# A two-layer decoder kernel: expert blocks split by token tile at both ends, bias rows loaded to one partition, fill matmuls taken out, router logits of the second tile taken before the norm

## The chip, the cores and the metric

One Trainium2 chip, all 8 cores, each with a share of the batch and no exchange between them. The metric is the device time of the slowest core, in microseconds (us). Every core has the engines TensorE (PE, with its weight loads PEld), VectorE (DVE), ScalarE (ACT), GpSimd (POOL) and SyncE (SP, which here only issues DMAs).

## The reference

Input x is 32 x 64 x 128 (batch, tokens, features), float32, with a context of the same shape and a key mask. Every stage is `x = layernorm(x + f(x))`:

- A: linear attention with 16 heads of 8 features, `phi(x) = elu(x) + 1`, biases on q, k and v.
- B: causal cross attention to the context, with biases.
- C: mixture of experts: `gate = softmax(x @ gate_w + gate_b)`, the two highest of 4 routed experts, and 2 shared experts whose mean is added. Each expert is `relu(x @ w1 + b1) @ w2 + b2` with 128, 512 and 128 features.
- D: causal self attention with rotary embedding on q and k, biases on q, k, v and output.
- E: attention to the context with a relative position bias and the key mask.
- F: one expert with exact gelu, scaled by its softmax weight: `y = (gelu(x @ W1 + b1) @ W2 + b2) * softmax(x @ Wr.T)[:, 7]`.

## The kernel before

A core has 4 batch elements, that is 256 tokens: two tiles t of 128 tokens. Everything is float32, and semaphores and the order of each engine's queue are written by hand; each engine works its own list in order. The activations x are kept with tokens on partitions (`x_new`) for the norms, and turned on PE (`turn_x`) and copied by ACT (`take_xT`) to `xT` for the matmuls.

**Start.** SP issues `xT_0`, then waits for `s_row_zero` (POOL's memset of `row`, L1245, 128 partitions x 900), then issues the bias rows (L275) and the second part of `pack_a` (L276) with the q weights, masks and identity, and all other loads. ACT issues the k and v weights. PE runs START_FILL = 7 fill matmuls (`keep_busy`, L305: bf16, 512 columns, result unused), then the bias matmuls of k (L314) and v (L316), the products of k (L321) and v (L324), after `s_pa` the q product (L328), and the state (L337).

**Attention body**, once for each of B, D and E. Scores (L418) go to `ps_s`; DVE takes the row maximum (L987) and shifts (L1001), ACT exponentiates (L753), PE turns the probabilities (L432), ACT or DVE copies them (L772, L1007), PE attends (L459), DVE divides (L929, L931), PE turns the heads (L466), ACT copies them with the bias (L782), PE projects (L470), DVE norms (L936, L940, L951). `keep_busy` stands between `turn_probs` and `attend` and after the second `attend`. In B the order after that is `turn_heads(1)`, `open_out(1)`, `turn_x(1,0)`, `project_out(1)`, and then the experts' first blocks of tile 0.

**Experts C.** 24 blocks j of 128 hidden features (4 for each of 6 experts): `hidden` (L559, 256 columns, both tiles; L550 where it is one tile) to one of three banks, ACT's relu (L792) to a ring of 6, `output` (L575) of each tile to the expert's bank LAG = 3 blocks later. The first HALF_BLOCKS = 4 blocks are done tile by tile, so that tile 0 can begin while tile 1 is being normed. The last three blocks' outputs go to tile 0 and then tile 1. DVE computes the gate weights in ten small steps, then sums the experts with them (L1094). Then PE opens the rotary banks with bias matmuls (L400), turns x of both tiles, and makes the rotary projections (L383); DVE multiplies by cos and sin (L975) and sums (L982); ACT and POOL spread the keys by head (L745, L1231).

**End.** In E's tail the router logits of tile t are a matmul (`gate`, L536) of the normed and turned x. DVE takes the maximum and shifts (L1067, L1069), POOL computes exp as a power of e (L1206), DVE makes the weight (L1075 to L1079), scales and adds (L1129), norms, and the result is written.

## Time and profile before

| | |
|---|---|
| time, median of 3 runs | 91.07 us (90.71 to 91.18) |
| profiled execution, its own time | 90.18 us |
| its span, slowest core | 88.0 us (the cores: 87.2 to 88.0) |
| PE busy | 79.5 us, 90% of the span |
| PE weight loads (beside PE) | 58.8 us, 67% |
| DVE busy | 52.9 us, 60% |
| ACT busy | 47.8 us, 54% |
| POOL busy | 23.7 us, 27% |
| chain that ended last | PE 76%, DVE 11%, ACT 5%, issue 2%, POOL 2% |
| DMA | 6.73 MB, nearly all of it within the first 29 us |

The span runs from the first to the last instruction of a core; the time of the execution is 2.18 us longer. The chain that ended last says that PE is on the path three quarters of the time, but a part of it is work that no result needs (L305), and the rest of the path crosses DVE, ACT and POOL in the attention bodies and in the last 5 us.

### The profile page before, as it was taken

The numbers are of one execution on the slowest core, as the hardware profiler recorded it, in microseconds if no ns is written. First come the engines' busy times: TensorE is split into PE (matmuls) and PEld (weight loads), VectorE is DVE, ScalarE is ACT, GpSimd is POOL, SyncE is SP. The second block draws the span as 40 slices with busy tenths as digits, with TensorE's granted clock in tenths as the row PEclk, the third lists the DMA queues.
The fourth block names the chain that finished last, engine by engine and source line by source line (L and its number), as shares of the span: only waits on it lengthen the run. The fifth ranks groups of instructions, "written<-read, shape, count | busy, mean of one in ns | idle before, by whom it ended". The sixth has DMA issues, their size and how long they took to land.

```text
span 88.0 us, 1860 instructions; the slowest of 8 cores (87.2 to 88.0 us)
## 1 busy us (share of the span) xinstructions
PE 79.5 (90%) x692; PEld 58.8 (67%) x692; DVE 52.9 (60%) x162; ACT 47.8 (54%) x122; POOL 23.7 (27%) x32
## 2 busy tenths in 40 slices
PE   6999996999989999999999998999989899999900
PEld 2595463347959899999999985347852278778700
DVE  0205899798734049952102758697765998742870
ACT  4115076479345655646464226969754488554850
POOL 7401156000002695000000025995000000227810
PEclk9999999999999999999999999999999999999999
DMA  1789899999995000000000000000000000000002
GB/s 13 129 220 257 229 281 272 300 346 331 255 134 205 2 0 0 4 0 0 7 0 0 0 0 0 0 0 7 0 0 0 0 0 7 0 0 0 0 0 60
DMA packets 3049, 6.73 MB, mean 77 GB/s; under 512 B 353, under 2 KB 1633, under 8 KB 3042
## 3 DMA queue, kind: packets, MB, share of 16 engines
q1 hardware_dynamic: 2754, 6.44, 27.4%
q10 hardware_dynamic: 288, 0.20, 0.7%
q8 instruction: 5, 0.08, 0.4%
q14 instruction: 2, 0.02, 0.0%
HBM read 6.50 MB, written 0.13 MB: 75 GB/s over the span
## 4 chain that ended last, share of the span: by engine, by line
PE 76%; DVE 11%; ACT 5%; issue 2%; POOL 2%; ACTq 0%; POOLq 0%
PE ps_s L559 10%; PE ps_m L459 7%; PE ps_s L575 6%; PE ps_s L418 5%; PE ps_s L305 4%; PE ps_t L432 4%; PE ps_m L575 4%; PE ps_s L550 3%; PE ps_t L575 3%; DVE row_max L987 3%; PE ps_m L470 3%; PE ps_m L305 2%; POOL g_exp L1206 2%; DVE heads L931 2%; DVE shifted L1001 2%
## 5 line engine op out<-in xcount | busy, mean ns | idle before, releaser
L792 ACT ACTIVATE shifted<-ps_s,pc 128x256 f32<-128x256 f32 (+1 forms) x36 | 14.5, 426 | 11.4 <-PE ps_s L559 7.6
L1189 POOL TENSOR_TENSOR rstd<-var_eps,minus_half 128x1 f32<-128x1 f32 x7 | 4.1, 584 | 48.5 <-DVE var_eps L944 48.5
L559 PE MATMUL ps_s<-xT,w_ff 128*128 128x256 f32 x40 | 11.9, 380 | 0.0
L987 DVE TENSOR_REDUCE row_max<-ps_s 128x16 f32<-128x1024 f32 x6 | 7.3, 1220 | 1.8 <-PE ps_s L418 1.7
L575 PE MATMUL ps_s<-w_ff,shifted 128*128 128x128 f32 x48 | 8.0, 280 | 0.0
L1001 DVE TENSOR_TENSOR shifted<-ps_s,row_max 128x512 f32<-128x512 f32 x12 | 7.7, 685 | 0.2
L575 PEld LDWEIGHTS ps_s<-w_ff,shifted 128*128 128x128 f32 x48 | 7.4, 191 | 0.6
L753 ACT ACTIVATE probs<-shifted 128x512 f32<-128x512 f32 x9 | 5.5, 631 | 2.4 <-DVE shifted L1001 2.3
L559 PEld LDWEIGHTS ps_s<-xT,w_ff 128*128 128x128 f32 x40 | 6.1, 192 | 0.0
L432 PE MATMUL ps_t<-pa,probs 128*128 128x128 f32 x36 | 5.7, 281 | 0.2
L432 PEld LDWEIGHTS ps_t<-pa,probs 128*128 128x128 f32 x36 | 4.0, 140 | 2.3 <-ACT probs L753 1.9
L550 PE MATMUL ps_s<-xT,w_ff 128*128 128x128 f32 x32 | 5.4, 291 | 0.1
L418 PE MATMUL ps_s<-k_heads_B,qT 64*64 64x512 f32 x32 | 4.8, 610 | 0.7 <-ACT qT L737 0.4
L1240 POOL TENSOR_TENSOR rel_keys<-rel,key_neg 128x1024 f32<-128x1024 f32 x2 | 4.7, 2358 | 1.7 <-DMA rel<-in_rel_table 1.7
L575 PEld LDWEIGHTS ps_m<-w_ff,shifted 128*128 128x128 f32 x32 | 4.8, 191 | 0.4
L575 PE MATMUL ps_m<-w_ff,shifted 128*128 128x128 f32 x32 | 4.9, 274 | 0.0
L305 PE MATMUL ps_s<-nothing 128*128 128x512 bf16 x10 | 4.0, 554 | 0.9 <-POOL nothing L1244 0.9
L550 PEld LDWEIGHTS ps_s<-xT,w_ff 128*128 128x128 f32 x32 | 4.2, 191 | 0.6 <-ACT shifted L792 0.4
L575 PE MATMUL ps_t<-w_ff,shifted 128*128 128x128 f32 x32 | 4.5, 280 | 0.1
L575 PEld LDWEIGHTS ps_t<-w_ff,shifted 128*128 128x128 f32 x32 | 4.1, 191 | 0.3 <-ACT shifted L792 0.3
L1094 DVE SCALAR_TENSOR_TENSOR y_C<-ps_m,g_weights,y_C 128x128 f32<-128x128 f32 x4 | 1.2, 347 | 4.5 <-PE ps_m L575 4.5
L772 ACT COPY probsT<-ps_t 128x512 f32<-128x512 f32 x6 | 3.5, 587 | 0.7 <-PE ps_t L432 0.4
(185 smaller groups left out, 165.3 us busy)
## 6 DMA issues: line engine op xcount, KB each, us to landing
w_ff<-in_w_experts SPq DMA_DIRECT2D x7, 512.0 KB, 12.9
pc<-in_pack_c SPq DMA_DIRECT2D x1, 605.0 KB, 10.8
rel<-in_rel_table SPq DMA_DIRECT2D x2, 256.0 KB, 17.1
b<-in_b_rows SPq DMA_DIRECT2D x1, 448.0 KB, 17.3
pb<-in_pack_b SPq DMA_DIRECT2D x1, 289.5 KB, 5.4
pa<-in_pack_a SPq DMA_DIRECT2D x1, 204.5 KB, 4.9
pb<-in_pack_b SPq DMA_DIRECT2D x1, 128.5 KB, 4.8
xT<-in_xT SPq DMA_DIRECT2D x1, 128.0 KB, 3.0
```

Of the source, the lines that this page charges most:

```text
L305: pe.matmul(bank_[:], nothing[:].broadcast_to([P, P]), nothing[:].broadcast_to([P, 512]), start=True, stop=True)
L418: mm = pe.matmul(ps_s[t][half][batch(b), :], q[rows_, batch(b)], k_heads[lay.name][rows_, t * BT + b, :, :], start=False, stop=True, skip_ ...
L432: mm = pe.transpose(ps_t[half][:, i * P:(i + 1) * P], probs[:, t, first:first + 2, :], ident)
L459: mm = pe.matmul(ps_m[t][batch(b), i * 2 * HV:(i + 1) * 2 * HV], probsT[:, t, i, batch(b)], v_heads[lay.name][:, t * BT + b, i, :], start= ...
L550: pe.matmul(h_bank[j % 3][:, tok(t)], w1(expert(f, 0), j), xT[:, 1 + 3 * f, tok(t)], start=True, stop=True).then_inc(s_mm1, 1)
L559: pe.matmul(h_bank[j % 3][:, 0:N], w1(e, j % FB), xT[:, 1 + 3 * f, :], start=True, stop=True)\
L575: pe.matmul(acc_bank[group][t][:, t * D:(t + 1) * D], h[:, (f * C_BLOCKS + j) % RING, tok(t)], w2(e, j % FB), start=first and t == 0 and g ...
L753: act.activation(probs[:, t, some, :], shifted[:, t, some, :], ACT.Exp, scale=HD**-0.5 if lay is not LAYER_E else 1.0).then_inc(s_exp, 1)
L792: act.activation(h[:, k % RING, some], h_bank[j % 3][:, some], ACT.Relu if f == 0 else ACT.Gelu, bias=W("C_b1" if f == 0 else "F_b1")[:, j ...
L987: dve.tensor_reduce(row_max[:, t, :], ps_s_tile[t][:].rearrange("p (h k) -> p h k", k=S), AX.X, ALU.max)\
L1001: dve.tensor_tensor(shifted[:, t, some, :], ps_s[t][half][:].rearrange("p (h k) -> p h k", k=S), row_max[:, t, some].unsqueeze(2).broadcas ...
L1240: pool.tensor_tensor(rel_keys[:, t, :, :], rel[:], key_neg[:, t, :].unsqueeze(1).broadcast_to([P, H, S]), ALU.add)\
```

## The change

Six things, in order of the program.

1. `row` becomes one partition, its memset and SP's wait for it are gone, and every matmul with a bias row contracts over one partition. The second load of `pack_a` is split: first the q weights and q bias (`s_pa_q`, waited for by the q product), then the rest (`s_pa`). START_FILL is 6. The bias matmuls of v follow the products of v, and DVE makes `phi_k` ahead of the copy of v.
2. In the attention bodies all `keep_busy` calls around `turn_probs` and after `attend` are gone (those between E's scores stay). In D's tail `centre_gate` (4 matmul instructions) stands in the place of one.
3. In B's tail `turn_x(1,0)` comes ahead of `turn_heads(1)`, DVE norms tile 0 before it divides the heads of tile 1, ACT copies xT of tile 0 before the heads, and `project_out(1)` stands behind the first two hidden blocks.
4. The first 8 blocks of C (APART) are done tile by tile with outputs 3 blocks behind, and the last 4 blocks as well, tile 0 wholly before tile 1. ACT's `deviation(2,0)` (Ln and Exp for the norm of tile 0) stands between the relus 21 and 22 of tile 1. DVE adds the shared experts before the gate's steps.
5. Behind the experts: `turn_x(2,0)` first, the rotary bias matmuls spread between the projections; the first pair of projections (keys of tile 0) gets its bias on DVE, in two instructions instead of one; the rotary sums follow their products at once, but `rope_sum(1,1)` stands behind the row maximum of D's tile 0. POOL waits for `s_rope_q` before it spreads E's keys.
6. At the end: the logits of tile 1 are made from the sum ahead of the norm (`open_turned_sum`, `turned_sum`, ACT's `take_turned_sum`, `gate_raw` with centred weights), and scaled with `rstd` when they are shifted. `turn_x(4,1)` stands before outputs 1 to 3 of tile 0.

The diff, cut to its core:

```diff
-HALF_BLOCKS = 4
-START_FILL = 7
+APART = 2 * F // P
+START_FILL = 6
+TOGETHER = C_BLOCKS - FB
@@ sync
-            sp.wait_ge(s_row_zero, 1)
-            sp.dma_start(row[0:1, :], rows).then_inc(s_rows, 16)
-            sp.dma_start(pa[:, FIRST_A:], pack_a[:, FIRST_A:]).then_inc(s_pa, 16)
+            sp.dma_start(row[:], rows).then_inc(s_rows, 16)
+            sp.dma_start(pa[:, FIRST_A:SECOND_A], pack_a[:, FIRST_A:SECOND_A]).then_inc(s_pa_q, 16)
+            sp.dma_start(pa[:, SECOND_A:], pack_a[:, SECOND_A:]).then_inc(s_pa, 16)
@@ tensor: attention_body
-                if lay is not LAYER_E:
-                    keep_busy(ps_m[0], 2 if lay is LAYER_B else 3)
                 turn_probs(lay, 0, 0)
-                keep_busy(ps_m[1], 1)
                 turn_probs(lay, 0, 1)
-                keep_busy(ps_m[1], 1)
                 attend(lay, 0, 0)
...
-                    keep_busy(ps_t[0], 1)
+                    centre_gate()
+                elif lay is LAYER_B:
+                    turn_x(1, 0)
                 else:
-                    keep_busy(ps_t[0], 2 if lay is LAYER_B else 1)
-                if lay is LAYER_E:
                     open_last(0)
                 turn_heads(lay, 1)
                 open_out(lay, 1)
+                if lay is LAYER_B:
+                    first_tile_C()
+                    return
+                if lay is LAYER_E:
+                    open_turned_sum()
...
+            def turned_sum():
+                pe.matmul(ps_s[1][1][:, 0:P], W("E_wo"), headsT[:, 1, :], start=False, stop=True)\
+                    .then_inc(s_turned_sum_mm, 1)
+            def gate_raw():
+                pe.wait_ge(s_turned_sum, 1)
+                pe.matmul(logits_F[1], turned_y[:], gate_centred[:], start=True, stop=True).then_inc(s_gate_mm, 1)
+            def first_tile_C():
+                for j in range(APART):
+                    if j >= LAG:
+                        output(0, j - LAG, 0)
+                    hidden_half(0, j, 0)
+                    if j == 1:
+                        project_out(LAYER_B, 1)
+                    if j == 5:
+                        gate(0, 0)
+                turn_x(1, 1)
+                for j in range(APART - LAG, APART):
+                    output(0, j, 0)
+            def feed_forward_C():
...
+                for j in range(TOGETHER, TOGETHER + LAG):
+                    hidden_half(0, j, 0)
                     for t in range(T):
                         output(0, j - LAG, t)
+                hidden_half(0, C_BLOCKS - 1, 0)
+                for j in range(TOGETHER, C_BLOCKS):
+                    output(0, j, 0)
+                for j in range(TOGETHER, C_BLOCKS):
+                    hidden_half(0, j, 1)
+                    if j == C_BLOCKS - 2:
+                        output(0, TOGETHER, 1)
+                for j in range(TOGETHER + 1, C_BLOCKS):
+                    output(0, j, 1)
+            def first_tile_F():
+                for j in range(3):
+                    hidden_half(1, j, 0)
+                    if j == 1:
+                        gate_raw()
+                output(1, 0, 0)
+                hidden_half(1, 3, 0)
+                turn_x(4, 1)
+                open_last(1)
+                for j in range(1, F_BLOCKS):
+                    output(1, j, 0)
@@ tensor: behind the experts
-            open_rotated(0, 0)
+            turn_x(2, 0)
             open_rotated(0, 1)
+            project_rotated(0, 0)
+            project_rotated(0, 1)
             open_rotated(1, 0)
-            turn_x(2, 0)
+            turn_x(2, 1)
             open_rotated(1, 1)
-            project_rotated(0, 0)
-            turn_x(2, 1)
-            project_rotated(0, 1)
             project_rotated(1, 0)
             project_rotated(1, 1)
@@ scalar
+                for t in range(T):
+                    for j in range(TOGETHER, C_BLOCKS):
+                        if t and j == TOGETHER + 2:
+                            deviation(2, 0)
+                        activate(0, j, t=t)
@@ vector: attention_body
+                    if lay is LAYER_D and t == 0:
+                        rope_sum(1, 1)
...
+                if lay is LAYER_B:
+                    normalize(n, 0, y_sum[0])
+                    divide_heads(1, lay)
...
@@ gpsimd
-            pool.memset(row[:], 0.0).then_inc(s_row_zero, 1)
+            pool.memset(minus_mean[:], -1.0 / D).then_inc(s_minus_mean, 1)
+            pool.wait_ge(s_rope_q, T)
             mask_keys("E", slice(0, HH))
```

## Rows read from the trace of the kernel before

**Rows 1.** Spans and granted clock of two cores: core, span, clock.
```profile
core 2: 88.0 us, clock 0.990
core 7: 88.0 us, clock 1.000
```

**Rows 2.** B's stretch, core 2: all (PE PEld DVE ACT POOL, clock), then L305 alone.
```profile
18.80:26.20 7.40, 6.87 (x94) 5.48 (x95) 5.32 (x12) 4.62 (x12) 0.00 (x0) 1.00 1.01 293
...
18.80:26.20 7.40, 1.14 (x3) 0.31 (x4) 1.00 1.01 293
```

**Rows 3.** Timeline of the start, core 2: start, us, engine, line, operation, idle before.
```profile
0.75 0.85 POOL L1245 MEMSET row<- 128x900 f32 x1
1.63 0.29 SPq L275 DMA_DIRECT2D row<-in_rows  x1
4.18 0.55 PEld L314 LDWEIGHTS ps_t<-row 128*128 128x128 f32 x4 [1.04 <-DMA row<-in_rows]
```

**Rows 4.** Timeline of the start, core 7.
```profile
0.88 3.17 PE L305 MATMUL ps_s<-nothing 128*128 128x512 bf16 x7 [0.88 <-POOL nothing L1244]
3.84 1.06 PE L314 MATMUL ps_t<-row 128*128 128x128 f32 x4
7.66 0.52 PE L337 MATMUL ps_s<-v_ones,phi_k 64*128 64x144 f32 x4 [0.37 <-DVE phi_k L882]
```

**Rows 5.** Timeline of B's body, core 2, around the fill matmuls.
```profile
19.50 1.24 ACT L772 COPY probsT<-ps_t 128x512 f32<-128x512 f32 x2
20.26 1.08 PEld L459 LDWEIGHTS ps_m<-v_heads_B,probsT 128*64 128x64 f32 x32 [0.32 <-ACT probsT L772]
```

**Rows 6.** Timeline, core 2, from B's last heads to the first expert blocks.
```profile
24.49 0.26 DVE L929 RECIPROCAL den_inv<-ps_m 128x16 f32<-128x16 f32 x1 [0.54 <-PE ps_m L459]
24.99 0.40 DVE L951 TENSOR_SCALAR x_new<-ps_m,mean_var,rstd 128x128 f32<-128x128 f32 x1
26.24 0.90 PE L550 MATMUL ps_s<-xT,w_ff 128*128 128x128 f32 x6
```

**Rows 7.** Timeline, core 2, ACT within the expert blocks.
```profile
29.52 1.31 ACT L792 ACTIVATE shifted<-ps_s,pc 128x128 f32<-128x128 f32 x4 [0.59 <-PE ps_s L550]
31.95 0.20 ACT L832 ACTIVATE g_exp<-g_shifted 128x8 f32<-128x8 f32 x1
```

**Rows 8.** Chain that ended last, core 2: start, us, engine, tile, line.
```profile
37.02 0.44 PE ps_m L575 x4
37.46 0.43 PE ps_s L559 x2
...
47.56 1.78 PE ps_t L575 x16
```

**Rows 9.** Timeline, core 2, behind the experts.
```profile
50.26 0.35 DVE L951 TENSOR_SCALAR x_new<-y_C,mean_var,rstd 128x128 f32<-128x128 f32 x1
51.35 0.71 PE L383 MATMUL ps_m<-xT,pc 128*128 128x128 f32 x4
52.10 0.42 DVE L975 TENSOR_TENSOR rotating<-ps_m,pc 128x256 f32<-128x256 f32 x1 [0.19 <-PE ps_m L383]
52.88 1.28 ACT L745 ACTIVATE k_heads_D<-qkT,pa 128x128 f32<-128x128 f32 x4 [0.29 <-DVE qkT L982]
54.52 1.19 PE L418 MATMUL ps_s<-k_heads_D,qkT 64*64 64x512 f32 x8 [0.28 <-DVE qkT L982]
55.74 1.23 DVE L987 TENSOR_REDUCE row_max<-ps_s 128x16 f32<-128x1024 f32 x1 [0.88 <-PE ps_s L418]
```

**Rows 10.** Timeline of the end, core 2.
```profile
79.31 1.65 POOL L1206 TENSOR_TENSOR g_exp<-base_e,g_shifted 128x8 f32<-128x8 f32 x1
81.82 1.65 POOL L1206 TENSOR_TENSOR g_exp<-base_e,g_shifted 128x8 f32<-128x8 f32 x1 [0.85 <-DVE g_sum L1075]
82.38 1.11 PE L575 MATMUL ps_t<-w_ff,shifted 128*128 128x128 f32 x8
84.14 0.35 DVE L1129 SCALAR_TENSOR_TENSOR y_F<-ps_t,g_probs,x_new 128x128 f32<-128x128 f32 x1
```

More of the change, by code:

```diff
@@ L521, in attention_body @@
                 else:
-                    if lay is LAYER_E:
-                        gate(1, 0)
-                    first_tile(0 if lay is LAYER_B else 1)
-                    if lay is LAYER_E:
-                        gate(1, 1)
+                    turned_sum()
+                    gate(1, 0)
+                    first_tile_F()
             def gate(f, t):
@@ new lines, in feed_forward_C @@
+            def feed_forward_C():
+                for j in range(APART):
+                    if j >= LAG:
+                        output(0, j - LAG, 1)
+                    hidden_half(0, j, 1)
+                    if j == 2:
+                        gate(0, 1)
+                for j in range(APART, TOGETHER):
+                    hidden(j)
+                    for t in range(T):
+                        if t or j - LAG >= APART:
+                            output(0, j - LAG, t)
+                for j in range(TOGETHER, TOGETHER + LAG):
+                    hidden_half(0, j, 0)
@@ new lines, in feed_forward_C, with feed_forward_F @@
+                for j in range(TOGETHER + 1, C_BLOCKS):
[11 more added lines that the diff above has]
+                    output(1, j, 0)
+            def feed_forward_F():
+                for j in range(F_BLOCKS):
+                    hidden_half(1, j, 1)
+                for j in range(F_BLOCKS):
+                    output(1, j, 1)
@@ L812, in attention_body @@
                     deviation(lay.norm + 1, 0)
-                take_headsT(lay, 1)
-                take_xT(lay.norm + 1, 0)
+                if lay is LAYER_B:
+                    take_xT(1, 0)
+                    take_headsT(lay, 1)
+                else:
+                    if following:
+                        take_centred()
+                    take_headsT(lay, 1)
+                    take_xT(lay.norm + 1, 0)
                 if following:
@@ L817, in attention_body @@
                     take_q(following, 0)
+                    deviation(lay.norm + 1, 1)
                 else:
+                    if lay is LAYER_E:
+                        take_turned_sum()
                     act.wait_ge(s_pc, 16)
-                    for j in range(3):
+                    for j in range(APART if lay is LAYER_B else F_BLOCKS):
                         activate(lay is LAYER_E, j, t=0)
-                if following:
-                    deviation(lay.norm + 1, 1)
-                if not following:
-                    activate(lay is LAYER_E, 3, t=0)
                 take_xT(lay.norm + 1, 1)
@@ L875, in lin_features @@
             def lin_features():
+                for t in range(T):
+                    dve.wait_ge(s_lin_exp, t + 1)
+                    dve.scalar_tensor_tensor(phi_k[:, t, :], exp_k[:, t, :], 1.0, relu_k[:, t, :], ALU.min, ALU.add)\
+                        .then_inc(s_phi_k, 1)
                 dve.wait_ge(s_lin_kv, T + 1)
@@ L879, in lin_features @@
                     .then_inc(s_v_lin, 1)
-                for t in range(T):
-                    dve.wait_ge(s_lin_exp, t + 1)
-                    dve.scalar_tensor_tensor(phi_k[:, t, :], exp_k[:, t, :], 1.0, relu_k[:, t, :], ALU.min, ALU.add)\
-                        .then_inc(s_phi_k, 1)
             def lin_queries():
@@ L1097, in feed_forward_C @@
             def feed_forward_C():
-                for step in range(2, GATE_STEPS):
-                    gate_step(step)
                 shared_bias()
@@ L1102, in feed_forward_C @@
                     start_sum_C(t)
+                dve.wait_ge(s_mm2[T - 1], SHARED)
+                for t in range(T):
+                    add_sum_C(t, 1, acc_bank[0][t][:, t * D:(t + 1) * D], 1.0 / NS)
+                for step in range(2, GATE_STEPS):
+                    gate_step(step)
                 dve.wait_ge(s_gate, GATE_STEPS)
```

208 lines of the change are left out of this document (115 added, 93 removed).

## The prediction

> **What bounds the kernel now.** First the spans of all cores: all eight lie between 87.2 and 88.0 us, so no single core is disturbed, and the sum has to hold for core 2 and core 7 alike [rows 1]. Then the chain that ended last: PE is on it for 76%. In the expert blocks this is plain: outputs and hidden alternate, 0.44 and 0.43 us, with no gap, and the last outputs take 1.78 us in one piece [rows 8]. Nothing but fewer or better overlapped PE instructions helps there. Everywhere else the chain's PE pieces have to be read with the timeline beside them, since PE works its list in order and the chain view follows PE whenever PE was busy, also with fill matmuls. Last come the timelines around each edit: at the start a load and the fills end last, in the bodies ACT and DVE, behind the experts the path norm, turn, projection, keys, scores, and at the end POOL's two powers.
>
> **1. The start.** SP issues the bias rows at 1.63, when POOL's memset of 0.85 us is done; on core 2 PE sat 1.04 us until the rows were there, at 4.18 [rows 3]. Without the memset the issue follows SP's first DMA at about 1.1, so 0.5 us earlier, as does every load behind it. On core 7 the rows were there sooner and the seven fills ended last: 3.17 us, so 0.43 apiece, and the bias matmuls began at 3.84 [rows 4]; six fills end 0.43 earlier. The bias matmuls of v (4 instructions) are behind the products of k now. On core 7 they ran at 0.21 apiece (1.06 us for 4 with the pipeline's tail [rows 4]); so k's products end up to 0.43 + 0.85 = 1.3 us earlier. But the state (L337, at 7.66 [rows 4]) needs v as well, and the same 16 matmuls stand ahead of v's end as before: it gains the fill, 0.43, and some 0.15 from DVE's order, since `phi_k` is made while PE still works on v and only v's copy is behind it. I take 0.55. Bounds: 0.2 (the k and v weights, which no edit makes earlier, end last) and 0.9 (core 2, where the rows' 0.5 and the end of the wait for the second load add up). The second load being two adds one DMA issue, 0.3 to 0.4 us of SP's queue [rows 3], for all loads behind; the 0.5 us of the memset cover it. That contraction over one partition costs what it costs over 128 has no row; most such matmuls lie beside waits, so I take 0, with 0.2 either way.
>
> **2. The fills in the bodies.** B loses 6, D 6 (one of them for `centre_gate`), E 3. In the stretch of B's body three of them were 1.14 us busy in the records [rows 2], but one steps only 0.22 us of PE. The chain view has two or three in each body. I don't count them: B's first `attend` started at 20.26 after 0.32 us of waiting for ACT's copy of probabilities, and ACT was copying without a pause from 19.50 to 20.74 [rows 5]. So ACT is late there, and a fill less gives 0.1 us, the distance between the end of ACT's first copy (20.12) and `attend`. Twice, for B and D, because in E the row maximum of tile 1 is late: 0.2 in total. Bounds 0 and 1.3 (six on the path by 0.22). `centre_gate`'s four instructions fit in the wait for the heads.
>
> **3. B's tail.** DVE norms tile 0 first, so the heads of tile 1 begin after it: 0.5 us later than 24.49. PE does `turn_x(1,0)` at 25.0, `turn_heads(1)` at 25.65, `open_out` 0.22, and the first hidden block at 25.98 instead of 26.24 [rows 6]: 0.26 gained. The norm of tile 1 comes 0.45 later; what would be late next is tile 1's first hidden block, but 8 blocks of tile 0 now stand ahead of it (at some 30.1), and xT is there by 30.0.
>
> **4. The expert blocks.** The PE work: 24 x (0.44 + 0.43) = 21.0 us [rows 8], the gates' 8 small instructions some 0.67, a turn and the projection 0.36, together 22.05. ACT needs 0.33 for a half block [rows 7] against PE's 0.44, so with outputs three blocks behind PE has no gap; before, blocks 0 to 3 had gaps, since 26.24 to 49.34 is 23.1 us. Now a new wait: between relus 21 and 22 of tile 1, ACT has `deviation(2,0)`. Counted from the end of tile 0's outputs: sum 0.35, statistics 0.5, Ln and Exp until 1.6, relu 22 until 1.95, relu 23 until 2.3, last output 2.54, where PE alone would need 8 x 0.22 = 1.76. So 0.78 is lost, and waiting behind it on ACT are the two relus, on PE the last outputs and all of D. End of outputs: 25.98 + 22.05 + 0.78 = 48.81 instead of 49.34. That Ln and Exp between relus need no table load I read from the gate's Exp of 0.20 us there [rows 7]; were it wrong, two loads of 1.3 us would follow.
>
> **5. Behind the experts.** Tile 0's x is normed before tile 1's outputs end, so `turn_x(2,0)` runs at once: projection at 48.81 + 0.67 = 49.5 instead of 51.35 [rows 9]. Of these 1.85 us most goes again. DVE does tile 0's two rotary products with bias (two of 0.3 instead of one of 0.42 [rows 9]) and the sum ahead of tile 1's norm, which ends at 48.81 + 2.6; tile 1's turn and ACT's copy end at + 3.3, and only then does ACT spread the keys of tile 0, 1.28 us [rows 9], until + 4.6. Scores of D at 53.45 instead of 54.52 [rows 9]: 1.07 gained in all since B's tail. Then `rope_sum(1,1)` stands behind the row maximum of 1.23 us and ahead of the first shift: 0.22 back. Net of parts 3 to 5: 0.85. Bounds 0.1 (ACT's keys and the wait for the norm of tile 1 are just as late as before) and 1.4. POOL's new wait holds E's keys until then, but they are not needed for another 9 us.
>
> **6. The end.** The second power waited for the logits of tile 1 and ran from 81.82; the first had ended at 80.96 [rows 10]. Logits from the sum are shifted by about 80.05, so the powers follow each other: 82.62, 0.85 us earlier. What is late next is PE: tile 1's outputs ended at 83.49 [rows 10]. `turn_x(4,1)` stands earlier, PE stalls 0.4 for the norm and has 0.35 more to do ahead, less one gate and with outputs 1 to 3 covering ACT's copy; I get hidden blocks at 80.8 instead of 81.1 and the end at 82.95. The weight is there at 83.3, the sum y_F at 83.35 instead of 84.14 [rows 10]: 0.8. Bounds 0.3 (PE late) and 0.9.
>
> **The sum:** 0.55 + 0.2 + 0.85 + 0.8 = 2.4 us. The profiled execution would go from 90.18 to 87.8, its span from 88.0 to 85.6. It lay 0.9 below the median of 91.07; from the median I get 88.7, 2.6% less.
>
> **Rivals.**
> - **Clock (slower).** The fills were PE's only work in some waits. At the start, after an idle engine, a fill of 512 columns took 0.43 us [rows 4], that is 1.2 GHz; in the bodies it steps 0.22, that is 2.4 GHz. If the waits left by missing fills let the clock fall in a body, its PE pieces on the chain double: from 20.3 to 25.9 they sum to some 4.3 us in B, the same in D. One such fall costs 4.3 and gives 88.7 + 4.3 = 93.0; a change of sign comes at a bit over half of one. Against it: without the 1.14 us of fills, PE is still busy for 5.7 of the 7.4 us of B's stretch [rows 2], and no new wait is over 1 us. The Trainium skill, "TensorE: Matmul & The Clock Gate", section "What's actually happening", says that the throttled state is the default and activity releases it, which speaks against taking fills out; the granted clock of 1.00 in that stretch [rows 2] has only been seen with them. 13%.
> - **Nothing behind the experts.** The deviation's stall and ACT's order take all of parts 3 to 5: 0.55 + 0.2 + 0.1 + 0.8 = 1.65, 89.4. For it: four hand-overs in a row, each estimated. 17%.
> - **Fills are on the path.** The chain view is right and all six count, 1.3 instead of 0.2: 87.6. Against it stands PE's wait before `attend` [rows 5]. 12%.
> - **It does not do what it says.** A table load in each of the two places of part 4, or POOL or SP late by a microsecond: 88.7 + 2.6 = 91.3, no change. 5%.
> - The forecast itself, 86.9 to 89.2 by its own bounds: 53%.
>
> **How the numbers follow.** The measurement of this kernel can tell some 0.5%, so 90.6 to 91.5 is no change. Faster: forecast, the second and the third rival, 82%; no change 5%; slower 13%. For 8 in 10 the range reaches from 87.0, past the case with fills on the path, to 90.5, past the case with nothing gained behind the experts; the clock's case stays out.
>
> **What would show each step.** Start: the bias matmuls at 3.5 on core 7, the state at 7.1. Fills: ACT's copies of probabilities still without a pause. B's tail: the first hidden block 0.25 earlier relative to B's last `attend`. Experts: no waits over 0.1 us on PE until the last four, there 0.8; scores of D 4.6 us behind the last output. End: the two powers back to back, and DVE's y_F released by its own weight, not by PE. Wrong it would be with a granted clock below 1.00 between 10 and 80 us, matmuls of 128 columns stepping by 0.21 instead of 0.11, or a table load among the relus.

## The result and the profile after

The changed kernel takes **95.02 us** (median of 5, 94.74 to 96.33), the kernel before 91.07 us (90.41 to 91.18): ratio 1.0448, interval 1.0399 to 1.0497. It is 4.5% slower, where 2.6% faster was forecast. Medians are over all executions; ratios leave out those in which one die ran over 1% longer than the other at a lower clock, or which took over 1.5% more than the kernel's shortest. The execution profiled took 94.87 us with a span of 93.1.

The spans are the first thing to read. Before, all eight lay within 0.8 us. After, the view of the cores has this (core, span, mean granted clock):

```profile
core 0: 92.4 us, clock 0.970
...
core 2: 87.7 us, clock 0.992
...
core 4: 93.1 us, clock 0.963
core 5: 91.5 us, clock 1.000
...
core 7: 88.0 us, clock 0.979
```

Three cores run at 87.7 to 88.1, no slower than before [rows 1], and five at 91.1 to 93.1. All cores run the same instructions, so what differs is not the list of work. Cores 1 and 5 are 3 us longer at a mean clock of 1.000, so there is more to it than what the clock column says. On the page of core 4 (busy time by engine, then the granted clock in 40 slices):

```profile
PE 83.6 (90%) x694; PEld 61.8 (66%) x696; DVE 52.7 (57%) x163; ACT 50.0 (54%) x132; POOL 23.1 (25%) x32
...
PEclk9999999999999999999999995559999999999999
```

Slices 25 to 27, from 56 to 62 us, are at half clock. PE's list cut to windows shows the edges (window and its length, PE busy with its instructions, granted clock, then two columns on the DMAs):

```profile
50.00:55.00 5.00, 4.67 (x32) 1.00 0.00 0
55.00:56.00 1.00, 0.87 (x5) 0.83 0.00 0
56.00:62.00 6.00, 6.00 (x36) 0.50 0.00 0
62.00:64.00 2.00, 1.93 (x15) 0.88 0.00 0
```

The granted level is 1.2 GHz there (the lower level, below) and 2.4 GHz on both sides (the upper level). In the timeline of the same stretch, the rotary projection behind the bias products (PE and its weight loads; start, us, engine, line, operation, idle before):

```profile
52.50 0.71 PE L422 MATMUL ps_s<-row 1*128 1x128 f32 x4
53.13 0.71 PE L399 MATMUL ps_m<-xT,pc 128*128 128x128 f32 x4
...
55.39 1.00 PE L422 MATMUL ps_s<-row 1*128 1x128 f32 x4
...
56.32 0.93 PEld L399 LDWEIGHTS ps_m<-xT,pc 128*128 128x128 f32 x4 [0.23 <-issue]
56.32 1.22 PE L399 MATMUL ps_m<-xT,pc 128*128 128x128 f32 x4
...
59.18 1.99 PE L440 MATMUL ps_s<-k_heads_D,qkT 64*64 64x512 f32 x8
```

L422 is the bias product, "1*128 1x128": it contracts over the one partition that the row now has. The first pair runs at the upper level, and tile 1's pair, three microseconds later, is where the level falls. Scores of D come at 59.18; before, on core 2, at 54.52 [rows 9].

The second place is the start. First core 4, then core 7:

```profile
3.55 1.22 PE L326 MATMUL ps_t<-row 1*128 1x128 f32 x4
4.70 0.93 PEld L330 LDWEIGHTS ps_t<-pa,xT 128*128 128x128 f32 x4 [0.22 <-issue]
4.70 1.22 PE L330 MATMUL ps_t<-pa,xT 128*128 128x128 f32 x4
...
6.71 1.22 PE L336 MATMUL ps_s<-row 1*128 1x128 f32 x4
7.85 0.50 PEld L340 LDWEIGHTS ps_m<-xT,pa 128*128 128x128 f32 x2 [0.22 <-issue]
...
9.01 0.85 PE L349 MATMUL ps_s<-v_ones,phi_k 64*128 64x144 f32 x4
```
```profile
3.55 0.79 PE L326 MATMUL ps_t<-row 1*128 1x128 f32 x4
4.27 0.71 PE L330 MATMUL ps_t<-pa,xT 128*128 128x128 f32 x4
...
5.36 0.71 PE L336 MATMUL ps_s<-row 1*128 1x128 f32 x4
...
6.63 0.52 PE L349 MATMUL ps_s<-v_ones,phi_k 64*128 64x144 f32 x4
```

Same list, and the first bias product at 3.55 on both. Core 7 goes over to the upper level during it, so that its state products (L349) start at 6.63. Core 4 stays at half pace, 1.22 for four products in place of 0.71, until after the state at 9.01. Two things are visible here. PE pauses 0.22 us (0.1 at the upper level) when it goes from a product over one partition to one over 128 and back. And on core 4 the upper level has not come when the last of these products is done, although both cores run the same list; whether the products are the reason is what the experiments ask.

**A measure that separates the two places.** In a kernel the span of a core less the start of its state products (L349 here) is nearly the same on all cores that keep their clock. Before it is 80.2 to 80.4 on all eight, though their state products start anywhere from 6.87 to 7.74. So I split each span into the start (up to the state) and the rest, and call them that below.

| profiled execution | start of state, by core | the rest, by core |
|---|---|---|
| before | 6.87 to 7.74 | 80.24 to 80.40 |
| after, cores 2, 6, 7 | 7.04, 6.63, 6.63 | 80.66, 81.47, 81.37 |
| after, cores 1, 5 | 9.01, 9.29 | 82.09, 82.21 |
| after, cores 0, 3 | 9.08, 9.01 | 83.32, 83.29 |
| after, core 4 | 9.01 | 84.09 |

Core 2 is the only one that no clock event touches after its start: the reordering and the pauses together have made its rest 0.35 us longer. Cores 6 and 7 lose 0.8 to a dip in the expert blocks (below). Cores 1 and 5 are at the lower level beyond their state (the fills at 10.56 on core 5 still take 1.46 for three). Cores 0, 3 and 4 fall behind the experts as well.

### The profile page after: what moved, and what is told of

It is laid out like the page before. It is cut to its first block, busy times and chain, and to the rows that moved or that the text cites. A ratio compares the mean times of both kernels' runs of the same rounds, so it can differ in the third digit from the quotient of the medians.

```text
span 93.1 us, 1891 instructions; the slowest of 8 cores (87.7 to 93.1 us)
## 1 busy us (share of the span) xinstructions
PE 83.6 (90%) x694; PEld 61.8 (66%) x696; DVE 52.7 (57%) x163; ACT 50.0 (54%) x132; POOL 23.1 (25%) x32
## 4 chain that ended last, share of the span: by engine, by line
PE 71%; DVE 16%; ACT 6%; issue 3%; POOL 2%; ACTq 0%; DVEq 0%; POOLq 0%
PE ps_s L592 7%; PE ps_s L440 7%; PE ps_s L617 6%; PE ps_s L601 6%; PE ps_s L317 4%; PE ps_t L617 4%; DVE row_max L1082 4%; PE ps_m L617 4%; PE ps_m L481 4%; DVE shifted L1096 2%; PE ps_t L454 2%; PE ps_m L492 2%; ACT probs L826 2%; PE ps_m L399 2%; PE ps_s L422 2%
## 5 line engine op out<-in xcount | busy, mean ns | idle before, releaser
L866 ACT ACTIVATE shifted<-ps_s,pc 128x128 f32<-128x128 f32 (+1 forms) x44 | 16.5, 395 | 10.5 <-PE ps_s L592 5.8
L592 PE MATMUL ps_s<-xT,w_ff 128*128 128x128 f32 x64 | 11.3, 279 | 0.0
L592 PEld LDWEIGHTS ps_s<-xT,w_ff 128*128 128x128 f32 x64 | 9.1, 192 | 0.2 <-ACT shifted L866 0.2
L617 PE MATMUL ps_s<-w_ff,shifted 128*128 128x128 f32 x48 | 8.7, 282 | 0.0
L601 PE MATMUL ps_s<-xT,w_ff 128*128 128x256 f32 x24 | 7.2, 381 | 0.0
L617 PE MATMUL ps_t<-w_ff,shifted 128*128 128x128 f32 x32 | 5.3, 292 | 0.3 <-ACT shifted L866 0.2
L1335 POOL TENSOR_TENSOR k_heads_B<-kT_E,pa 128x2048 f32<-128x2048 f32 x1 | 3.6, 3632 | 2.1 <-DVE qkT L1077 2.1
L601 PEld LDWEIGHTS ps_s<-xT,w_ff 128*128 128x128 f32 x24 | 3.6, 192 | 0.0
```

What stands on the lines that cost most here:

```text
L592: pe.matmul(h_bank[(mine - 1) % 3][:, tok(t)], w1(expert(f, j), j % FB), xT[:, 1 + 3 * f, tok(t)], start=True, stop=True).then_inc(s_mm1, 1)
L601: pe.matmul(h_bank[(step(0, j) - 1) % 3][:, 0:N], w1(e, j % FB), xT[:, 1, :], start=True, stop=True)\
L617: pe.matmul(acc_bank[group][t][:, t * D:(t + 1) * D], h[:, (f * C_BLOCKS + j) % RING, tok(t)], w2(e, j % FB), start=first and f == 0 and ( ...
L866: act.activation(h[:, k % RING, some], bank_[:, some], ACT.Relu if f == 0 else ACT.Gelu, bias=W("C_b1" if f == 0 else "F_b1")[:, j:j + 1]) ...
```

## The experiments

Ratios are against runs of the kernel before on the same chip.

**Is it the row?** The changed kernel with its rows zeroed (by VectorE) and used over 128 partitions. The zeroing comes with it, and the rows are loaded behind the two parts of the q load instead of ahead of them.

```diff
-        row = sb("row", [1, WIDTH_ROWS])
+        row = sb("row", [P, WIDTH_ROWS])
-            sp.dma_start(row[:], rows).then_inc(s_rows, 16)
...
+            sp.wait_ge(s_row_zero, 1)
+            sp.dma_start(row[0:1, :], rows).then_inc(s_rows, 16)
-  ... ones, b2[0:1, NS + NE, :] ...
+  ... ones, b2[:, NS + NE, :] ...
+            dve.memset(row[:], 0.0).then_inc(s_row_zero, 1)
```

> The changed kernel, but the bias rows lie in a tile of 128 partitions again (VectorE zeroes it at the start, the rows are loaded behind the two parts of the q load), and every bias matmul contracts over 128 partitions; still six fills at the start and none in the bodies. Theory 1 (one-partition matmuls are what hurts: they leave the clock at its lower level at the start and behind the experts, and PE pauses some 0.2 us each time it changes between them and full ones): all cores at the higher level by 6 us, no fall at 55 to 60 us, spans 85.5 to 87, time 88.5 to 90. Theory 2 (the missing fills are what hurts): as the changed kernel, 93 to 95 us, with several cores in the start at half speed until 11 us.

Measured: 92.03 us, ratio 1.019 (1.0153 to 1.0226), outside both ranges. Over half of the 4.5% is gone, and no core falls behind the experts any more. Two things spoil the reading. Cores 4 and 5 were at the lower level for a while in B's body (on core 4 the granted clock was 0.56, 0.50, 0.50 and 0.73 from 21 to 25 us), in a kernel without body fills and without one-partition products. That makes their rest 80.2 to 80.3, where five others have 79.2 to 79.4, and core 5 is the slowest; I come back to it below. (Core 2 has 80.1 at a clock of 1.00, with a wait of PE for ScalarE in the first expert blocks: the measure holds only where no wait differs.) And the rows came late, as on core 3, where PE stood idle 1.88 us and then ran nearly its whole start at half pace:

```profile
5.50 1.22 PE L327 MATMUL ps_t<-row 128*128 128x128 f32 x4 [1.88 <-DMA row<-in_rows]
```

So this run changed more than the row's shape, and the start stayed open.

**Is it too few fills at the start?**

```diff
-START_FILL = 6
+START_FILL = 8
```

> The changed kernel with eight fill matmuls at the start instead of six; the bias rows stay on one partition, no fills in the bodies. Theory 1 (one-partition matmuls): the start is still late on some cores, 92 to 95 us, the fall behind the experts stays. Theory 2 (missing fills at the start): every core is at the higher level by 6 us, the start costs at most 0.4 us more than on the changed kernel's good cores, and the time is 90 to 91.5 with the fall behind the experts still there on some cores.

Measured: 95.53 us, ratio 1.0583 (1.0537 to 1.0629), if anything slower. Four cores have their state at 9.86, the others at 7.14 to 7.70. Two more fills don't bring the level up in time. Core 7, one of the early ones, is at the lower level from 21 to 24 us, in B's body, as cores 4 and 5 were above.

**The row alone, in the kernel before.**

```diff
-        row = sb("row", [P, WIDTH_ROWS])
+        row = sb("row", [1, WIDTH_ROWS])
-            sp.wait_ge(s_row_zero, 1)
-            sp.dma_start(row[0:1, :], rows).then_inc(s_rows, 16)
+            sp.dma_start(row[:], rows).then_inc(s_rows, 16)
...
-  ... ones, b2[:, NS + NE, :] ...
+  ... ones, b2[0:1, NS + NE, :] ...
...
-            pool.memset(row[:], 0.0).then_inc(s_row_zero, 1)
```

> The kernel before with the one-partition rows alone: no memset, no wait for it, bias matmuls over one partition; seven fills at the start, all fills in the bodies, the old order. Theory 1 (one-partition matmuls): the rows and all loads are 0.5 us earlier, but some cores start at half speed until 11 us and each change of shape costs 0.2 us: 93 to 96 us. Theory 2 (missing fills): 90.5 us, the 0.5 us of the memset gained and nothing lost.

Measured: 93.9 us, ratio 1.0408 (1.0379 to 1.0436). This edit alone, with all fills and the old order in place, and with the rows loaded earlier, gives a loss nearly as large as the whole change. The state starts at 8.86 on seven cores (6.87 to 7.74 before), and the rest is 82.7 to 83.2 in place of 80.3. Seven have a stretch below 1.00 between 50 and 60 us (core 2: 0.54 from 53 to 56), where the rotary bias products run; the eighth, core 7, comes back late from its start instead.

**The missing fills alone, in the kernel before** (all 15 `keep_busy` calls' worth in the bodies of B, D and E taken out). This was the rival that I had given 13%.

```diff
-                if lay is not LAYER_E:
-                    keep_busy(ps_m[0], 2 if lay is LAYER_B else 3)
                 turn_probs(lay, 0, 0)
-                keep_busy(ps_m[1], 1)
                 turn_probs(lay, 0, 1)
-                keep_busy(ps_m[1], 1)
...
-                    keep_busy(ps_t[0], 1)
...
-                    keep_busy(ps_t[0], 2 if lay is LAYER_B else 1)
```

> The kernel before without the 15 fill matmuls of the attention bodies (those at the start, in the first stage and between the last layer's scores stay). Theory of the prediction (ScalarE is late there, a fill less gives 0.1 us twice): 90.9 us, granted clock 1.00 up to 83 us on all cores. Chain view (all six on the path): 89.8 us. Clock theory (the fills keep the clock up): a fall below 1.00 in a body on some cores, 93 to 95 us.

Measured: 90.91 us over ten executions, ratio 1.0008 (0.9965 to 1.0051). In the profiled one the granted clock is 1.00 on all cores from 12 to 84 us, and the rest is 80.02 to 80.11: 0.25 us less than before, too little for the median to show. That is not the whole story. In five of the ten executions one or two cores have a mean clock of 0.970 to 0.972 and spans of 89.0 to 90.9 us, and only one of these five is in the ratio. The kernel before has no core with such a mean in 31 executions on three chips, apart from one execution with two cores at 0.87. So without the fills the clock does fall at times. Where in the program it fell is not on record, and a loss that half of the executions don't have is not the one looked for.

**The new order without the one-partition row.** Rows over 128 partitions, zeroed by VectorE in two pieces, so that the 384 columns the start needs are loaded second in SP's list and the others later; seven fills at the start; the fills of the bodies in place, 13 of the 15 (`centre_gate` stands for one, and E has one less). This is the full-rows version from here on.

```diff
+            dve.memset(row[:, 0:EARLY], 0.0).then_inc(s_row_zero, 1)
+            dve.memset(row[:, EARLY:], 0.0).then_inc(s_row_zero, 1)
...
+            sp.wait_ge(s_row_zero, 1)
+            sp.dma_start(row[0:1, 0:EARLY], rows[:, 0:EARLY]).then_inc(s_rows, 16)
...
+            sp.wait_ge(s_row_zero, 2)
+            sp.dma_start(row[0:1, EARLY:], rows[:, EARLY:]).then_inc(s_rows_late, 16)
```

> The changed kernel with its bias rows over 128 partitions again and loaded early: VectorE zeroes the first 384 columns and SP loads them second, zeroes and loads the rest later; seven fills at the start and the fills of the attention bodies back. Order of the stages, split of the experts and end as in the changed kernel. Theory (one-partition matmuls and a start that lets PE wait are what cost the time): higher clock level everywhere, scores of the self attention at most as late as before, time 88.3 to 89.8, below the kernel before by 0.5 to 2 us. Rival (the order behind the experts and the split are themselves slower): 91 us or more at a clock of 1.00.

Measured: 89.44 us, ratio 0.9892 (0.9868 to 0.9917). The loss has become a gain of 1.1%. No core is touched:

```profile
core 0: 87.2 us, clock 1.000
...
core 4: 86.2 us, clock 0.998
```

The rest is 79.82 to 79.91 on all eight, so the order is worth 0.47 us behind the start, and the state starts at 6.25 to 7.38.

**The same without the fills of the bodies.**

```diff
-                    keep_busy(ps_m[0], 2 if lay is LAYER_B else 3)
...
-                    keep_busy(ps_t[0], 2)
```

> As the version of the changed kernel with 128-partition rows loaded early, seven start fills and body fills, but without the fills of the bodies. If ScalarE hides them: the same time within 0.3 us. If the fills keep the clock: falls to 0.5 for some 3 us in the first cross attention on some cores, and 1.5 to 3 us more.

Measured: 89.16 us, ratio 0.989 (0.9848 to 0.9933). The medians can't be told apart. The rest can: 79.19 to 79.34 against 79.82 to 79.91, so 13 fills cost 0.6 us with this order, and 15 cost 0.25 with the old one. The median misses it: in the profiled executions the slowest core's state started at 7.77 in this kernel and at 7.38 in the other. As to the clock, this kernel and the three reordered ones below that have no body fills either show no stretch below 1.00 from 12 to 84 us on any core, and no core has a mean below 0.986 in their 21 executions. Against that stand the falls in B's body on cores 4 and 5 of the first experiment (in each of its four executions one or two cores have a mean of 0.971 or 0.972), the one on core 7 of the second, and five of ten executions of the old order: all in kernels without body fills. So missing fills can let the clock fall, and what keeps it up in this kernel is not shown. They don't explain the loss: the kernel before with the row alone has it with all fills in place.

**One-partition products in one place at a time.** From the full-rows version: only the eight bias products of the start, or only the later ones (gates, rotary, bias of the last expert). The tile, its zeroing and its loads stay as they are.

```diff
-  pe.matmul(ps_t[t][:, 0:D], ones, R("bkv_lin")[:, 0:D], ...
+  pe.matmul(ps_t[t][:, 0:D], ones[0:1, :], R("bkv_lin")[0:1, 0:D], ...
...
-  R("D_b" + TURNED[i][kind]), ones, ...
+  R("D_b" + TURNED[i][kind])[0:1, :], ones[0:1, :], ...
```

> As the version with 128-partition rows loaded early and all fills, but the eight bias matmul instructions of the start (keys and values) contract over one partition of the same tile. Nothing else differs, loads and waits included. Theory 1 (one-partition matmuls don't hold the clock): several cores at half speed until 9 to 11 us, time 2 to 3.5 us above the version with full ones. Rival (load order and the missing fill did it): the same time plus 0.4 us for two changes of shape.

> As the version with 128-partition rows loaded early and all fills, but the bias matmuls behind the start (gates, rotary biases, last expert's bias) contract over one partition. Theory 1: each group between full matmuls costs about 0.2 to 0.4 us of PE, seven groups of which five are on the path, so 1 to 1.5 us, and on some cores the clock falls behind the experts, another 1.3 us. Rival (only the wait for the norm of tile 1 lets the clock fall): no difference in the falls, 0.5 us at most.

Measured: 92.78 us, ratio 1.0268 (1.025 to 1.0287), and 92.7 us, ratio 1.0263 (1.0219 to 1.0307). Each place alone costs nearly 4% against the full-rows version.

With the start's eight alone, seven cores have their state at 9.43 and one at 7.34. Core 0, of the seven:

```profile
3.98 1.22 PE L331 MATMUL ps_t<-row 1*128 1x128 f32 x4
...
9.43 0.85 PE L354 MATMUL ps_s<-v_ones,phi_k 64*128 64x144 f32 x4
```

The rest is 80.87 to 81.27 on those seven (still slow behind the state) and 79.86 on core 5, exactly that of the full-rows version.

With the later ones alone, the state starts at 6.29 to 7.63 as it should, and the rest has three values: 81.2 on cores 0, 4 and 6, which keep their clock; 82.8 to 82.9 on four; 83.84 on core 1. So without any fall these products cost 81.2 - 79.85 = 1.35 us, which I put down to the pauses: a step of the kind shown above takes 0.1 more at each change. A fall costs another 1.6 or 2.65. Another execution, of 92.87 us, has the same on core 1 (90.6 us at 0.960) and core 2 (90.3 at 0.968). Core 1 of the profiled one (windows of PE: busy, granted clock):

```profile
50.00:52.00 2.00, 1.92 (x14) 1.00 0.00 0
52.00:54.00 2.00, 1.88 (x8) 0.64 0.00 0
54.00:56.00 2.00, 2.00 (x9) 0.50 0.00 0
56.00:58.00 2.00, 2.00 (x9) 0.50 0.00 0
58.00:60.00 2.00, 2.00 (x26) 0.65 0.00 0
```

PE is busy for 1.92 and 1.88 of the two stretches of 2 us in which the level falls. The full-rows version has the same waits there, or longer ones (VectorE's norm of tile 1: 0.40 us against 0.20 here), and does not fall. What this kernel has there and the full-rows version has not are three groups of one-partition products; the level falls in the third, which starts at 52.38.

**Is it the bias, or any product over one partition?** In the full-rows version nothing but the seven fills, which feed nobody, is cut to one partition.

```diff
-                keep_busy(ps_s[1][1], START_FILL)
+                for _ in range(START_FILL):
+                    pe.matmul(ps_s[1][1][:], nothing[0:1, :].broadcast_to([1, P]),
+                              nothing[0:1, :].broadcast_to([1, 512]), start=True, stop=True)
```

> The full-rows version (89.44 us) with one edit: the seven filling products at the start contract over one partition of the zeroed tile in place of 128; every bias product stays at 128 partitions, as do the row loads. Theory (products over one partition leave TensorE at its lower level, whoever issues them): several cores run their start at the pace of 0.21 us for a 128-column product until 6 to 9 us or later, the state product of those comes at 8.5 to 9.5 us and not at 6.7 to 7.4, and the time is 91.5 to 92.8 us. Rival (what costs in the bias products is the pause at each change of shape alone, or the late rows): the fills have no product behind them that they delay by more than one such pause of 0.22 us, so the time is 89.4 to 89.7 us and the state products come as in the full-rows version.

Measured: 91.03 us, ratio 1.0079 (1.005 to 1.0107), by the two ratios 1.9% above the full-rows version. A little less than the 91.5 expected, and clear of the rival's 89.4 to 89.7. Core 4 with one-partition fills, then core 7 of the full-rows version:

```profile
0.88 3.16 PE L329 MATMUL ps_s<-nothing 1*128 1x512 bf16 x7 [0.88 <-POOL nothing L1371]
3.98 1.22 PE L333 MATMUL ps_t<-row 128*128 128x128 f32 x4
...
6.70 1.06 PE L343 MATMUL ps_s<-row 128*128 128x128 f32 x4
```
```profile
0.88 3.17 PE L322 MATMUL ps_s<-nothing 128*128 128x512 bf16 x7 [0.88 <-POOL nothing L1369]
3.84 0.97 PE L331 MATMUL ps_t<-row 128*128 128x128 f32 x4
4.64 0.61 PE L335 MATMUL ps_t<-pa,xT 128*128 128x128 f32 x4
```

The seven fills take the same time in both, 3.16 and 3.17 us, and PE looks equally busy. Yet with fills over 128 partitions the pace of the products shows the upper level from some point between 3.7 and 6 us on, and with fills over one partition only from 6.9 to 9.8, on all eight cores (state at 7.95 to 8.54 against 6.25 to 7.38). The rest, 79.93 to 80.26, is nearly that of the full-rows version. So it is the kind of product that decides here, not what it is for, what it waits for, or what its pauses cost (0.14 here: the bias products start at 3.98 in place of 3.84).

**Where the rest of the forecast went.** Two edits of the order without body fills: the rotary sum of tile (1,1) ahead of the row maximum of layer D again, and the deviation of tile (2,0) behind the last relu.

```diff
-                    if lay is LAYER_D and t == 0:
-                        rope_sum(1, 1)
...
+            rope_sum(1, 1)
             attention_body(LAYER_D)
```

> The full-rows version without body fills (89.16 us), with the rotary sum of tile (1,1) ahead of the first row maximum of layer D again, as in the kernel before. Theory (the part of the gain that was lost behind the experts is the wait of scores D of tile 1 for that sum): scores D of tile 1 come 2.3 us behind those of tile 0 in place of 2.66, and the time falls by 0.2 to 0.4 us, to 88.8 to 89.0. Rival (tile 0's own chain sets the end and tile 1 only follows): the row maximum of tile 0 comes 0.2 us later, and the time stays at 89.2 or rises to 89.4.

Measured: 88.88 us, ratio 0.9849 (0.9826 to 0.9872); the rest is 79.11 to 79.35, on the median core 0.1 less, with ranges that overlap. The mechanism is as expected (scores of tile 1 come 2.17 behind those of tile 0 in place of 2.66), the size a third. Without this edit the sum sits between the first row maximum and the first shift, and the second row maximum comes 2.70 later (VectorE, core 7, full rows without body fills):

```profile
55.64 1.22 DVE L1087 TENSOR_REDUCE row_max<-ps_s 128x16 f32<-128x1024 f32 x1 [0.87 <-PE ps_s L445]
56.78 0.28 DVE L1082 TENSOR_TENSOR qkT<-rotating 128x128 f32<-128x128 f32 x1
56.98 1.28 DVE L1101 TENSOR_TENSOR shifted<-ps_s,row_max 128x512 f32<-128x512 f32 x2
58.34 1.22 DVE L1087 TENSOR_REDUCE row_max<-ps_s 128x16 f32<-128x1024 f32 x1
```

With the sum ahead of it, VectorE does it in its own wait for the scores (0.87 above), and the second maximum comes 2.46 later (core 2):

```profile
55.51 1.23 DVE L1087 TENSOR_REDUCE row_max<-ps_s 128x16 f32<-128x1024 f32 x1
56.77 1.29 DVE L1101 TENSOR_TENSOR shifted<-ps_s,row_max 128x512 f32<-128x512 f32 x2
57.97 1.21 DVE L1087 TENSOR_REDUCE row_max<-ps_s 128x16 f32<-128x1024 f32 x1
```

```diff
-                        if t and j == TOGETHER + 2:
-                            deviation(2, 0)
...
+                deviation(2, 0)
```

> The full-rows version without body fills (89.16 us), with the deviation of tile (2,0) behind the last relu of tile 1 on ScalarE in place of between its fifth and sixth. Theory (it holds TensorE's outputs up by 0.6 to 0.8 us, which is what the early deviation pays for): the output phase of tile 1 loses its idle stretch, the last sum comes 0.6 to 0.8 us earlier, and scores D of tile 0 wait for the deviation's chain instead; the net is between 0.4 us gained and 0.2 lost, 88.8 to 89.4 us. Rival (the chain behind the deviation is as long as the outputs left): 0.3 to 0.8 us lost, 89.5 to 90.0 us.

Measured: 89.28 us, ratio 0.9895 (0.9865 to 0.9925). In the medians nothing; in the rest 0.35 us lost (79.51 to 79.71). PE's last outputs do run through, six in 1.11 us, but the norm of tile 0 comes 0.66 later, and the row maximum of D 8.68 behind the last sum of tile 0 in place of 8.42. The early deviation is right where the change has it.

> The full-rows version without body fills (89.16 us) with both edits: the rotary sum of tile (1,1) ahead of the first row maximum, and the deviation of tile (2,0) behind the last relu of tile 1. Theory: the gains add where they lie in different phases, 88.3 to 88.9 us. Rival (both go through the same stretch of VectorE behind the experts, so that the later deviation pushes the rotary sum into the row maximum's place): 89.2 to 89.8 us.

Measured: 89.1 us, ratio 0.9858 (0.9832 to 0.9883), the rest 79.36 to 79.49: outside both ranges, and 0.15 more than with neither edit, where -0.1 and +0.35 would give 0.25. By the rest the best version is the one with the rotary sum alone, **88.88 us, 1.5% below the kernel before**; the ratios of the last three and of full rows without body fills overlap.

## Why the prediction was wrong

**The step that failed** is a term put at nothing, in the last sentence of part 1: "That contraction over one partition costs what it costs over 128 has no row; most such matmuls lie beside waits, so I take 0, with 0.2 either way." The kernel before with that one edit is at 1.0408, and in the full-rows version the start's eight products alone cost 3.8% and the later ones 3.7% (1.0268 and 1.0263 against 0.9892). It was bounded by a guess about durations alone, when the row [rows 4] has such a product over 128 partitions only. The products over one partition cost in two ways: 1.35 us for the later ones without any fall, which the pauses account for, and the clock, which was not in the bounds at all.

On the core that set the time, in the profiled execution, 7.5 us lie between the forecast span of 85.6 and the 93.1 found:

| term | forecast | core 4 | difference |
|---|---|---|---|
| state products start | 7.1 | 9.01 | 1.9 |
| the rest: new order, no body fills, full rows | 78.5 | 79.25 | 0.75 |
| pauses (core 2 against that version) | 0 | 80.66 - 79.25 | 1.4 |
| lower level beyond the state (core 4 against core 2) | 0 | 84.09 - 80.66 | 3.4 |

**The clock rival** had the sign, and its size, 93.0 with 4.3 for one fall, came near by luck: a fall cost 0.9 to 1.0 us in B's body (first experiment) and 1.6 or 2.65 behind the experts, and the rest of the loss is the late start and the pauses. Its cause was wrong: it laid the fall to the missing fills, and the kernel before without them is at 1.0008. The diff's other line on PE, the shape of the bias products, I had weighed as a duration only. The argument against the rival (PE busy in 5.7 of 7.4 us) held in the medians but not in every execution, as the falls in kernels without body fills show. And busy time turned out not to be what tells: core 1 above fell while busy for over nine tenths.

**Part 1, the start.** On the cores that keep their clock it held: bias products at 3.55 (forecast 3.5), state at 6.63 to 7.04 (forecast 7.1). But what counts is the slowest core. In the versions with full rows loaded early the state starts anywhere from 6.25 to 7.89, before from 6.87 to 7.74 in the profiled execution. It moves with when PE goes to the upper level, and on some cores with when the rows arrive (core 0 of the full-rows version waits for them until 4.46, core 7 runs from 3.84). The 0.55 was a gain of a good core, not of the kernel.

**Part 2, the fills.** Taken as 0.2 with ends of 0 and 1.3; in the old order 0.25, in the new one 0.6. Right that they are not all on the path; what their absence does to the clock in some executions was left to the rival.

**Parts 3 to 5.** From the state products to the first hidden block the full-rows version takes 18.28 us on core 2, before 18.50: the 0.26 of B's tail is nearly there. The expert blocks went the wrong way: from the first hidden block to the last sum of layer C it was 23.28 before and 23.86 in the full-rows version, so 0.6 more where 0.27 less was forecast. That PE has no gap before the last four blocks held (on core 2 it is busy for 20.00 of the 20 us from 26 to 46). But it had none before either: 23.94 of 24 us from 26 to 50, so the gaps that the sum took out were hardly there. What was mis-sized is the length of PE's list, counted as 22.05 (24 x 0.87 is 20.9, not 21.0, so 21.9). From the first hidden block to the end of the outputs it took 23.1 before, and 23.82 in the full-rows version (25.62 to 49.44), which is 23.0 without the stall of 0.78. The deviation's stall itself was sized well, 2.62 from the last sum of tile 0 to that of tile 1 (forecast 2.54). On core 2 of the kernel after:

```profile
48.63 0.34 DVE L1037 TENSOR_SCALAR x_new<-y_C,mean_var,rstd 128x128 f32<-128x128 f32 x1 [0.66 <-ACT rstd L793]
48.91 0.75 PE L617 MATMUL ps_t<-w_ff,shifted 128*128 128x128 f32 x4 [0.25 <-ACT shifted L866]
...
49.70 0.71 PE L422 MATMUL ps_s<-row 1*128 1x128 f32 x4
...
50.33 0.71 PE L399 MATMUL ps_m<-xT,pc 128*128 128x128 f32 x4
```

The rotary projection is at 50.33 instead of 51.35 [rows 9], 0.7 of which comes from the earlier start of this core. In the full-rows version scores of D come 4.63 behind the last sum, before 5.00: 0.37 gained (forecast about 0.5). And scores of tile 1 come 2.66 behind those of tile 0, against 2.27 before: `rope_sum`, taken at "0.22 back", cost 0.24 between the two row maxima and 0.1 in the end.

**Part 6, the end.** Right in its size. From E's scores to the sum y_F: 17.49 before, 16.64 in the full-rows version, 0.85 less where 0.8 was forecast. The two powers follow each other, as core 2 of the kernel after shows in one row, but there its last sum waits 0.45 for PE, which I had named as next in line; in the full-rows version VectorE has no wait there.

```profile
79.46 3.26 POOL L1319 TENSOR_TENSOR g_exp<-base_e,g_shifted 128x8 f32<-128x8 f32 x2
...
82.61 1.11 PE L617 MATMUL ps_t<-w_ff,shifted 128*128 128x128 f32 x8
...
83.83 0.35 DVE L1245 SCALAR_TENSOR_TENSOR y_F<-ps_t,g_probs,x_new 128x128 f32<-128x128 f32 x1 [0.45 <-PE ps_t L617]
```

Beyond the start, 1.85 of gain was forecast; the new order without body fills, with the rows over 128 partitions, gives 80.3 - 79.25 = 1.05.

## What to carry to other kernels

A product over one partition takes as long as one over 128 while it runs, saves a memset and a wait, and cost 4% of this kernel: keep bias rows at the partition count of their neighbours, and look at the spans of all cores before believing a good one. Where an edit changes an operation's shape and no row of the profile has the new shape, its bound must take in what it does to the clock and to its neighbours, not only its own duration. And split the span at a landmark early in the list: a part that repeats to 0.1 or 0.2 us on all cores shows edits of 0.25 to 0.6 us that medians of five runs don't. But it is read from one execution: that the old order without body fills loses its clock in half of its executions stood only in the spans of the others.

## What the runs showed of the hardware

- **A pause at each change of shape.** Between a product over one partition and the next over 128, the weight load waits 0.22 us for "issue" at the lower level; at the upper level the group's step goes from 0.52 (full-rows version, core 2, L427 at 49.38 to L404 at 49.90) to 0.63 (L422 to L399 above).
- **Products over one partition don't bring the upper level, and it can fall while they run.** Seen on several cores at the start of every kernel that had them there, and in the rotary projection of every kernel that had them there, where the falls begin between 51 and 57 us, with PE busy for 0.8 and more of the microsecond in which it fell. That the reason is how little of the array works in them is argued, not shown: no run varied the number of partitions between 1 and 128. Which cores are hit varies, and so does the time at which they come back.
- **The record of the granted clock starts late.** Cores 1 and 5 have a mean of 1.000 and run four products of 128 columns in 1.22 us until after 9. There the pace of known products tells the level, the column doesn't.
- **A dip to about 0.8 in dense work.** On core 7 of the kernel after, in the expert blocks, with no one-partition product near; core 6 has the same, at the same time, and their rest is 0.75 longer than core 2's. Its cause stays open.

```profile
35.00:41.00 6.00, 6.00 (x42) 1.00 0.00 0
41.00:45.00 4.00, 4.00 (x28) 0.82 0.01 4
```

The Trainium skill, "TensorE: Matmul & The Clock Gate", section "Why this matters for your kernels", says that a single matmul with a contraction of 32 takes the same time as one over 128 partitions. For a contraction of 1 the traces agree, as to the operation by itself (seven fills in 3.16 and 3.17 us), and the runs above show what it costs around it. The same page's "What's actually happening", cited in the prediction, has the throttled state as the default that activity releases: the seven fills over one partition, as busy in the records as full ones but with a rise some 3 us later than theirs, say that the engine's busy time in a profile is not that activity.
